# The last embedding table's places added to 16 columns, and a 32-row fourth chunk for two batches

**Profile.** One profiled execution on the slowest core, in us unless ns is written; L12 is line 12 of the kernel. 1 busy time (PEld: TensorE's weight loads), 2 busy tenths in 40 slices (PEclk: granted clock), 3 DMA queues, 4 the chain that ended last, 5 costly groups with the idle time before them and its releaser, 6 DMA issues.

```text
span 1519.8 us, 25559 instructions
## 1 busy us (share of the span) xinstructions
PE 1394.5 (92%) x7774; PEld 939.2 (62%) x7775; DVE 768.9 (51%) x2481; ACT 645.5 (42%) x1286; POOL 465.7 (31%) x505
## 2 busy tenths in 40 slices
PE   3899998999999999999978999998999999799994
PEld 2788887566676676676634555555555555466663
DVE  5466676410000000010456787887879787556443
ACT  1343433412212211212355665656475756455553
POOL 5436623220000000003256343424333121126555
PEclk9899999899999999999988999999999999999997
DMA  6301101433423423423010310101012013225331
GB/s 234 101 12 53 34 29 32 157 110 118 142 86 111 148 86 98 161 86 100 15 52 26 132 43 29 43 29 44 29 43 70 1 43 112 74 63 170 90 88 39
DMA packets 74288, 119.03 MB, mean 78 GB/s; under 512 B 10115, under 2 KB 56946, under 8 KB 73043
## 3 DMA queue, kind: packets, MB, share of 16 engines
q1 hardware_dynamic: 58754, 81.14, 17.0%
q0 software_dynamic: 15440, 36.73, 7.5%
HBM read 81.91 MB, written 41.07 MB: 81 GB/s over the span
## 4 chain that ended last, share of the span: by engine, by line
PE 74%; DVE 11%; issue 6%; ACT 4%; POOL 1%; DMA 1%; DVEq 0%; POOLq 0%; ACTq 0%; SPq 0%
PE banks L1593 15%; PE banks L1582 15%; PE banks L1381 5%; PE banks L1670 4%; PE banks L516 4%; PE banks L1684 4%; PE banks L1416 4%; PE banks L1440 4%; PE banks L1393 3%; PE banks L533 2%; PE banks L574 2%; PE banks L584 2%; PE banks L542 2%; PE banks L1449 1%; PE banks L1482 1%
## 5 line engine op out<-in xcount | busy, mean ns | idle before, releaser
L1593 PE MATMUL banks<-lin_w_area,all_big 128*128 128x256 f32 x1024 | 225.7, 381 | 2.4 <-ACT all_big L1886 1.3
L1582 PE MATMUL banks<-lin_xT_area,lin_w_area 128*128 128x512 f32 x512 | 226.0, 599 | 2.0 <-ACT lin_xT_area L1895 1.5
L1886 ACT ACTIVATE all_big<-banks,all_b1T 128x512 f32<-128x512 f32 x128 | 87.8, 687 | 319.4 <-PE banks L1582 319.4
L1593 PEld LDWEIGHTS banks<-lin_w_area,all_big 128*128 128x128 f32 x1024 | 193.2, 190 | 32.6 <-issue 5.6
L1582 PEld LDWEIGHTS banks<-lin_xT_area,lin_w_area 128*128 128x128 f32 x512 | 97.9, 192 | 118.4 <-issue 94.3
L1747 ACT ACTIVATE lin_w_area<-banks,all_f_shift,all_f_scale 128x512 f32<-128x512 f32 x128 | 99.6, 778 | 147.3 <-PE banks L1381 146.0
L2292 DVE TENSOR_TENSOR lin_y_area<-banks,lin_b_area 128x256 f32<-128x256 f32 x64 | 27.2, 425 | 193.9 <-PE banks L1593 193.9
L1309 POOL DMA_DIRECT2D out_moe<-lin_y_area x16 | 12.3, 768 | 367.4 <-issue 367.4
L1393 PEld LDWEIGHTS banks<-lin_w_area 64*128 64x128 f32 x512 | 41.3, 188 | 132.0 <-issue 106.1
L1393 PE MATMUL banks<-lin_w_area 64*128 64x256 f32 x512 | 92.2, 432 | 31.4 <-DVE lin_x_area L2052 31.2
L2045 DVE TENSOR_TENSOR lin_w_area<-lin_w_area 128x512 f32<-128x512 f32 x128 | 113.0, 883 | 10.2 <-ACT lin_w_area L1749 6.4
(11 more groups left out here) (329 smaller groups left out, 2526.3 us busy)
## 6 DMA issues: line engine op xcount, KB each, us to landing
lin_w_area<-in_L_ffn_W_dram SPq DMA_DIRECT2D x32, 1024.0 KB, 7.7
rows_moe<-lin_w_area SPq DMA_DIRECT2D x8, 1024.0 KB, 11.7
lin_x_area<-rows_moe SPq DMA_DIRECT2D x16, 512.0 KB, 9.3
out_moe<-lin_y_area POOLq DMA_DIRECT2D x16, 512.0 KB, 9.1
lin_xn<-rows_moe SPq DMA_DIRECT2D x39, 128.0 KB, 2.1
all_big<-in_L_ffn_expert_w_dram SPq DMA_DIRECT2D x8, 512.0 KB, 7.2
lin_y_area<-all_h SPq DMA_DIRECT2D x8, 512.0 KB, 3.9
lin_late_area<-in_L_ffn_expert_w_dram SPq DMA_DIRECT2D x8, 512.0 KB, 6.0
```

The lines of the kernel that those rows point to most:

```text
L1582: ins = pe.matmul(H_BANKS[n % 2], W1[q][:, k, n * P:(n + 1) * P], mxT[q][:, k, :], start=k == 0, stop=k == DC - 1)
L1593: ins = pe.matmul(Y_BANKS[t % 2][:, 0:D], hT[q][:, k, t * P:(t + 1) * P], W2[q][:, k, :], start=k == 0, stop=k == HC - 1)
L1886: act.activation(hT[q][:, n, :], H_BANKS[n % 2], ACT.Gelu, bias=c.b1T[:, bass.ds(e * HC + n, 1)])\
```

**Old kernel.**

| what | value |
|---|---|
| median of 3 runs | 1517.3 us (1515.9 to 1519.43) |
| the profiled execution: time, span | 1521.74 us, 1519.8 us |
| granted TensorE clock, mean share of full | 0.979 |
| TensorE busy | 1394.5 us (92%) |
| VectorE busy | 768.9 us (51%) |
| ScalarE busy | 645.5 us (42%) |

**Task.**

```python
out = jnp.zeros((flat.shape[0], D_PROJ), jnp.float32)
for i in range(4):
    l, r = (CUTOFF_ENDS[i], CUTOFF_ENDS[i + 1])
    mask = (flat >= l) & (flat < r)
    idx = jnp.clip(flat - l, 0, r - l - 1)
    e = jnp.einsum('nd,pd->np', embs[i][idx], projs[i])
    out = jnp.where(mask[:, None], e, out)
out = out * EMB_SCALE
...
h = h + _L0_attn_ref(_layernorm(h, axis=-1), L0_attn_QK, L0_attn_VO)
h = h + _L0_ffn_ref(_layernorm(h, axis=-1), ...)
```

**Modification.** The fourth chunk no longer has the four places of the last table side by side (64 columns and 64 of zeros). VectorE multiplies the places in the gathered rows and adds them to 16 columns of a 32-wide lane, one lane for each of the pair's two batches. The fourth chunk's transposes are made once for the pair, in the second `turn_rows`; ScalarE copies three chunks, and after the second also the 64 rows of the lanes. `embed` makes both batches at once: three chunks of 128 rows for each, then two matmuls of 32 rows, at rows 0 to 31 and 32 to 63. The router, which stood between the two embeddings, comes after both.

```diff
 turn_rows:
+            if p == 1:
+                for t in range(TT):
+                    ins = pe.transpose(c.bank[E + 1][0:TT * LANE, T + t * P:T + (t + 1) * P],
+                                       c.last[:, t].rearrange("p q d -> p (q d)"), c.ident[:])
...
-        def embed(j, p):
+        def embed(j):
             pe.wait_ge(s["catT_ready"], turn(j, 1))
             for t in range(TT):
-                for k in range(KC):
-                    ins = pe.matmul(c.bank[E + p][:, t * D:(t + 1) * D], catT[p][:, k, t * P:(t + 1) * P],
-                                    c.projT[:, k, :], start=k == 0, stop=k == KC - 1)
-            ins.then_inc(s["emb_ready"], 1)
+                for p in two:
+                    for k in range(KC):
+                        pe.matmul(c.bank[E + p][:, t * D:(t + 1) * D], catT[p][:, k, t * P:(t + 1) * P],
+                                  c.projT[:, k, :], start=k == 0, stop=False)
+                for p in two:
+                    lane = slice(LANE * p, LANE * (p + 1))
+                    ins = pe.matmul(c.bank[E + p][:, t * D:(t + 1) * D], lastT[lane, t * P:(t + 1) * P],
+                                    c.projT[lane, KC, :],
+                                    start=False, stop=True)
+                    if t == TT - 1:
+                        ins.then_inc(s["emb_ready"], 1)
...
             if after:
-                embed(j + 1, 0)
+                embed(j + 1)
             if before:
                 router(j - 1)
-            if after:
-                embed(j + 1, 1)
             average(j)
...
 copy_rows:
-            act.activation(catT[p][:].rearrange("p (b k) t -> p b (k t)", b=2), c.ps[:, E:E + 2, :], ACT.Copy)\
-                .then_inc(s["catT_ready"], 1)
+            banks = c.ps[:, E:E + 2, :].rearrange("p b n -> p (b n)")
+            ins = act.activation(turned_rows[p][:, 0:KC * T], banks[:, 0:KC * T], ACT.Copy)
+            if p == 1:
+                ins = act.activation(lastT, banks[0:TT * LANE, KC * T:KC * T + TT * P], ACT.Copy)
+            ins.then_inc(s["catT_ready"], 1)
...
 spread:
-            step(dve.tensor_tensor(
-                c.cat[:, to, EMB_AT[3]:EMB_USED].rearrange("p n (k d) -> p n k d", k=EMB_PACK),
-                c.narrow[:, to, :].rearrange("p n (k d) -> p n k d", k=EMB_PACK),
-                c.tier[:, at, 3:3 + EMB_PACK].unsqueeze(3).to_broadcast([P, n, EMB_PACK, EMB_D[3]]), ALU.mult))
+            packed = c.narrow[:, to, :].rearrange("p n (k d) -> p n k d", k=EMB_PACK)
+            step.run(dve.tensor_tensor(
+                packed, packed, c.tier[:, at, 3:3 + EMB_PACK].unsqueeze(3)
+                .to_broadcast([P, n, EMB_PACK, EMB_D[3]]), ALU.mult))
+            step(dve.tensor_reduce(c.last[:, :, p:p + n // TT, 0:EMB_D[3]].rearrange("p t q d -> p q t d"),
+                                   c.narrow[:, to, :].rearrange("p (q t) (k d) -> p q t d k", t=TT, k=EMB_PACK),
+                                   AX.X, ALU.add))
```

More of the change, by code:

```diff
@@ L45 @@
 EMB_ROWS = CUTS[3] - CUTS[1] + -(-(CUTS[4] - CUTS[3]) // EMB_PACK)
-EMB_USED = EMB_AT[3] + EMB_ROW
-CAT = 512
+CAT = EMB_AT[3]
 KC = CAT // P
+LANE = 32
 NOWHERE = 1 << 20
@@ L66 @@
 EXP_LO, EXP_HI = 2.061153622438558e-09, 485165195.4097903
-FRONT_STEPS, LINEAR_STEPS, POST_STEPS = 82, 158, 21
+FRONT_STEPS, LINEAR_STEPS, POST_STEPS = 83, 158, 21
 def turn(j, p):
@@ L186, in gpsimd @@
                            pattern=[[-1, P]], channel_multiplier=1).then_inc(ident_ready, 1)
-        pool.memset(c.cat[:, :, EMB_USED:CAT], 0.0).then_inc(consts, 1)
+        pool.memset(c.last[:], 0.0).then_inc(consts, 1)
         pool.iota(c.tile_no[:], [[1, MOE1_TILES]], base=0, channel_multiplier=0,
@@ L393, in front @@
     catT = carve(c.w1_area[1])
-    catT = [catT([P, KC, T]) for q in two]
+    turned_rows = [catT([P, KC * T]), catT([P, KC * T + TT * P])]
+    catT = [turned_rows[q][:, 0:KC * T].rearrange("p (k t) -> p k t", k=KC) for q in two]
+    lastT = turned_rows[1][0:TT * LANE, KC * T:KC * T + TT * P]
     xn_next, xn = (c.second_half([P, PT, D]) for n in range(2))
@@ L618, in tensor @@
         pe.wait_ge(proj_loaded, 16)
-        embed(0, 0)
-        embed(0, 1)
+        embed(0)
         turn_x(0)
@@ L2434, in lm_tower @@
         c.small = carve(c.late_area)
-        c.cat = carve(c.w1_area[0])([P, PT, CAT])
+        rows_in = carve(c.w1_area[0])
+        c.cat, c.last = rows_in([P, PT, CAT]), rows_in([P, TT, 2, LANE])
         c.zeros = c.w2_area[0]
         projections = carve(c.w2_area[1])
-        c.wide, c.projT = projections([P, PT, EMB_WIDE]), projections([P, KC, D])
+        c.wide, c.projT = projections([P, PT, EMB_WIDE]), projections([P, KC + 1, D])
         c.narrow = c.small([P, PT, EMB_ROW])
@@ L2493, in laid_out @@
     proj = [of[f"L0_tok_proj_{i}"] for i in range(4)]
-    out["projT"] = np.pad(np.concatenate(proj[:3] + [proj[3]] * EMB_PACK, 1), ((0, 0), (0, CAT - EMB_USED))).T
+    proj[3] = np.pad(proj[3], ((0, 0), (0, LANE - EMB_D[3])))
+    out["projT"] = np.concatenate(proj[:3] + [proj[3]] * PT, 1).T
     out["w_qkvT"], out["w_outT"], out["gate_wT"] = (
```

**Effect.** Run time went up by 0.63%.

| what | before | after |
|---|---|---|
| median, us | 1517.4 (1514.5 to 1520.4, 6 runs) | 1526.8 (1524.4 to 1532.3, 6 runs) |
| ratio to before, 95% interval | | 1.0063 (1.0049 to 1.0078) |
| span of the profiled execution, us | 1519.8 | 1524.6 |
| front stage ends (first transpose of the first mixture's rows), us | 276.7 | 281.1 |
| granted TensorE clock, mean of the profiled execution | 0.979 | 0.976 |

The change makes the kernel slower by 9.4 us, 7.4 to 11.8 by the interval. The profiled execution of the kernel before was longer than all its timed runs in this table, so the two traces show only 4.8 us of it; 4.4 us of that stand at the end of the front stage.

A forecast was written before the change was run, and what follows sets the result against it. TensorE was taken to pace each pair (some 29.5 us), with VectorE becoming the limit after the change. Router pairs 1.2, first pair 0.8, opening about 1 less 0.5 were summed to about 2.3 us: 1515.0 us, range 1511.8 to 1519.2.

The forecast's parts named there:

- The gain on TensorE, 0.7 to 1.0 us a pair of batches: Embeddings: two of sixteen transposes go (about 0.2 us), and side-by-side matmul pairs cost 0.5 to 0.65 us in place of 0.9.
- VectorE waits for TensorE three times in a pair: In a pair of batches, given as a sign that TensorE sets the pace, some 29.5 us.
- VectorE becomes the limit, with 0 to 0.4 us a pair left: Six pairs with a router: the later expert choice lets only 0 to 0.4 of 0.8 us remain, about 1.2 in all.
- The opening gains about 1 us and loses 0.5, and the first pair keeps 0.8: Opening embedding (10.21 us) gains about 1, loses 0.5 to VectorE's added sum and waits; the first pair, without router, keeps 0.8.
- The terms of the sum, 1.2, 0.8 and 0.5: Gains forecast for the six router pairs, the first pair and the opening embedding; the prediction's sum was about 2.3 us.
- The strongest way to the other side, 1520 us if the 32-row matmuls do not overlap: Fourth chunk: without overlap the expert choice ends 0.6 us later and VectorE holds up each pair some 0.5 us.
- the premise of the sum that TensorE's matmuls behind the router would take as long as before: Behind the router, in each pair: an unstated assumption that TensorE's work there keeps its duration, so only VectorE's lateness limits the gain.

**Why the prediction was wrong.**

**The main cause that the runs show is TensorE's clock, which the prediction did not reckon with.** In the front stage of the changed kernel the clock was at half, 1.2 GHz, for 17 us, in five of the six pairs that have a router; the kernel before had none of that in these pairs. Each fall lengthened the products of the probabilities from 3.72 to about 5.2 us and made the output addition wait 0.62 to 0.87 us for TensorE, 3.5 us in all; the front ended 4.4 us later. VectorE adds an estimated 1.6 us over the six pairs: its choice of experts starts 3.2 us later in the pair, since the router now follows both embeddings, and at full clock VectorE would set the end of each pair. Against that, the changed kernel had come 0.87 us earlier to the first of these pairs. A kernel with this order and full-depth chunks had both kinds of pair in one trace: 30.17 and 30.25 us with the clock at full, 30.75 to 30.96 where it fell, 29.50 to 29.71 before.

The mean clock alone proves less than it seems to. Over the whole execution the medians of the mean granted clock are 0.976 after and 0.982 before; (1 - clock) x span is 36.6 us after and 27.3 before, 9.3 us more, close to the 9.4 us that the kernel lost. That takes all time at low clock as lost, and by the traces the added low clock lies in the front, where VectorE's own lateness hides part of it: behind the front the changed kernel's trace has 42 us at half clock, the two traces of the kernel before 50 and 42. So the agreement of the two numbers is in part chance.

**What brings the clock down** is shown in part. The 32-row matmuls can do it in the old order: with them one at a time, the old order and the added sum, the clock stood at half for 34 us of the front and the kernel took 1550.6 us, and the same with full-depth matmuls had no fall in the front's pairs. The changed order, with the rest of the change, can do it without them: with every chunk at full depth the clock fell in three of six pairs. But the order alone, in the kernel before, did not bring it down in its trace. Every fall in these pairs comes within 2 us of the router's end; the router stands in the kernel before as well, without a fall. In several of the kernels some pairs fell and others, with the same instructions, did not. Which run of matmuls it takes stays open. Two more full-depth matmuls behind the router left three falls in place of five and gave no clear gain in time (1525.7 us).

Point by point:

- *The gain on TensorE, 0.7 to 1.0 us a pair of batches*: mis-sized. The transposes gave the 0.2 us forecast. The lanes do overlap, at 0.63 to 0.68 us a pair where 0.5 to 0.65 was forecast; but two full-depth matmuls take 0.86 and not 0.9, and the router behind the lanes takes 1.9 in place of 1.7. Two transposes (0.21 us) and 0.17 us of embedding and router are all: under 0.4 us.
- *VectorE waits for TensorE three times in a pair*: the middle one of the three waits, 1.44 us ahead of the normalization, ends with ScalarE's copy of the embedding. Nothing in the sum hung on that.
- *VectorE becomes the limit, with 0 to 0.4 us a pair left*: the mechanism was right, its size off. The one pair with a router that kept its clock ran through VectorE and took 29.75 us, 0.24 more than before; the choice of experts starts 3.2 us later in the pair, not 2.7, since the embeddings shrank less. For the pairs that fell, taking away the wait for TensorE leaves 0.14 to 0.36 us more than before, by estimate. The order moved alone, without lanes, made a pair 0.7 us longer through VectorE with the clock at full.
- *The opening gains about 1 us and loses 0.5, and the first pair keeps 0.8*: not shown, and near only by luck in one trace. The opening embedding went from 10.21 to 9.04 us, but in the second trace of the kernel before it took 9.27 without any change. At the start of the first pair with a router the changed kernel was 0.87 us ahead of the first trace and 0.52 behind the second, where 1.3 ahead was forecast. The terms of the sum, 1.2, 0.8 and 0.5, also add up to 2.5 and not 2.3, which changes nothing.
- *The strongest way to the other side, 1520 us if the 32-row matmuls do not overlap*: they overlap; the kernel was slower by another way.
- **The step that failed** is the premise of the sum that TensorE's matmuls behind the router would take as long as before: the products took about 5.2 us in place of 3.72. With it the term of 0 to 0.4 us gained in each pair with a router became a loss. Put together for the front, against the first trace: 0.87 us ahead at the first router, then 0.24 lost in the pair with its clock and 0.93 to 1.01 in each of the five that fell, which is a loss of 4.3; the trace has the front ending 4.4 us later.

Of the 9.4 us, 4.4 to 5.8 lie in the front (against the two traces of the kernel before). The rest, 3.6 to 5.0 us, is not settled. From the front's end to the end of the span the changed kernel's trace took 1243.5 us, those of the kernel before 1243.1 and 1241.5; both of these are of runs slower than their median. One spot in the second attention took 9.35 us where before it took 5.3 and 6.6, with a wait of 1.42 us inside a matmul; with eight transposes that nothing reads put at the start of TensorE's program, which gave it its old length, the wait was gone, but the kernel took 1527.0 us. That a later front upsets the later stages was not borne out: the kernel before, put back by 1.7 us, lost 2.1.

**What to carry to other kernels.**

Before matmuls are made shallower or packed together, look at what stands beside them: in this kernel a stretch of 32-row matmuls, matmuls of a few columns and transposes ended in half the clock for the full-depth work behind it, and pairs that had been spared 0.4 us of TensorE's work took about 1 us longer. Read the granted clock by stretches of a few us and not only the engine's busy share, which stayed at 92% here. When small work is moved from between two large blocks to behind them, ask also who waits for its result: the router's later end alone cost 0.7 us a pair on VectorE. And before a gain is read off one trace, look at how steady the piece is: the opening embedding of the same kernel took 10.21 us in one trace and 9.27 in the next.

**What the runs showed of the hardware that was not expected.**

- A single 32-row matmul of 256 columns among full-depth ones took 0.62 us, a full-depth one 0.43; a side-by-side pair took 0.63 to 0.68. So one alone cost more than the full depth, and the router behind lanes was 0.2 us longer (1.88 to 1.90 against 1.68 to 1.70).
- The granted clock fell to half at about 119.4 us of the changed kernel, behind 2.80 us, from 116.5 to 119.3, in all of which TensorE was busy by the profile.
- Eight transposes fewer in TensorE's program put a wait of 1.4 us between the two records of one matmul some 800 us later (1.4 to 2.0 us in three kernels of that length), with one more transfer on the instruction queue (50 in place of 49); at the old length it was gone.
